# Diagonal masks on TensorE for two query tiles, x in separate loads, and new orders and banks in a one-layer block

**Trace summary.** One profiled execution on the slowest core, in us unless ns is written; L12 is line 12 of the kernel. 1 busy time (PEld: TensorE's weight loads), 2 busy tenths in 40 slices (PEclk: granted clock), 3 DMA queues, 4 the chain that ended last, 5 costly groups with the idle time before them and its releaser, 6 DMA issues.

```text
span 72.6 us, 1412 instructions; the slowest of 8 cores (72.0 to 72.6 us)
## 1 busy us (share of the span) xinstructions
PE 63.4 (87%) x393; PEld 40.1 (55%) x393; DVE 58.4 (80%) x227; ACT 52.7 (73%) x132; POOL 38.0 (52%) x81
## 2 busy tenths in 40 slices
PE   0989976799988999999779989999999999899970
PEld 0969754355664886462442276233372565788960
DVE  0157999899999999999998998576318999999920
ACT  2514679769966678999959996999998647366620
POOL 5607899864874869660954701791002127647300
PEclk9999999999999999999999999999999999999999
DMA  0795000000000000000000000000000000010021
GB/s 0 208 194 158 10 0 0 0 0 9 0 14 0 0 0 0 0 0 0 0 0 0 0 5 9 0 0 0 0 0 0 0 9 0 0 36 0 0 72 36
DMA packets 2503, 1.38 MB, mean 19 GB/s; under 512 B 320, under 2 KB 2496, under 8 KB 2496
## 3 DMA queue, kind: packets, MB, share of 16 engines
q1 hardware_dynamic: 2352, 1.23, 7.1%
q10 hardware_dynamic: 144, 0.07, 0.3%
HBM read 1.03 MB, written 0.26 MB: 18 GB/s over the span
## 4 chain that ended last, share of the span: by engine, by line
DVE 38%; PE 28%; issue 10%; ACT 9%; POOL 6%; DMA 5%; DVEq 0%; POOLq 0%; ACTq 0%
ACT probs L524 5%; DMA x<-x_in 5%; DVE h L635 4%; DVE psum L565 4%; PE psum L809 4%; PE psum L909 3%; DVE ht L591 3%; PE psum L967 3%; DVE ht L586 3%; PE psum L929 2%; POOL hq L338 2%; PE psum L955 2%; ACT L414 2%; DVE hq L597 2%; PE psum L839 2%
## 5 line engine op out<-in xcount | busy, mean ns | idle before, releaser
L524 ACT ACTIVATE probs<-psum 128x1024 f32<-128x1024 f32 x20 | 19.0, 1032 | 1.1 <-PE psum L955 1.0
L967 PE MATMUL psum<-probs,v_sb 128*32 128x512 f32 x80 | 10.2, 602 | 0.1
L809 PE MATMUL psum<-ident 128*128 128x128 f32 x38 | 8.3, 359 | 1.9 <-POOL ident L318 1.9
L345 POOL TENSOR_TENSOR rstd<-vareps,half 128x1 f32<-128x1 f32 x8 | 4.4, 550 | 10.5 <-ACT square L475 10.5
L392 POOL TENSOR_SCALAR_AFFINE_SELECT probs<-probs 128x1024 f32<-128x1024 f32 x6 | 6.8, 1144 | 4.0 <-ACT probs L524 4.0
L809 PEld LDWEIGHTS psum<-ident 128*128 128x128 f32 x38 | 7.3, 268 | 2.0 <-POOL ident L318 1.9
L863 PE MATMUL psum<-wT,xT 128*128 128x352 f32 (+2 forms) x20 | 6.5, 423 | 0.5 <-ACT xT L427 0.4
L955 PE MATMUL psum<-qT,kT 32*128 32x512 f32 x40 | 5.9, 490 | 0.5 <-DVE kT L602 0.2
L872 PE MATMUL psum<-wT,xT 128*128 128x352 f32 (+2 forms) x20 | 6.3, 412 | 0.1
L955 PEld LDWEIGHTS psum<-qT,kT 32*128 32x128 f32 x40 | 2.8, 181 | 5.9 <-ACT probs L524 2.5
L338 POOL TENSOR_TENSOR hq<-ht,hscale 128x352 f32<-128x352 f32 (+1 forms) x5 | 3.6, 711 | 4.0 <-DVE ht L591 4.0
(11 more groups left out here) (134 smaller groups left out, 161.7 us busy)
## 6 DMA issues: line engine op xcount, KB each, us to landing
out<-x_out SPq DMA_DIRECT2D x4, 64.0 KB, 1.6
wraw<-in_L_ffn_w_gate SPq DMA_DIRECT2D x1, 192.0 KB, 3.5
wraw<-in_L_ffn_w_up SPq DMA_DIRECT2D x1, 192.0 KB, 3.3
x<-x_in SPq DMA_DIRECT2D x1, 192.0 KB, 4.1
wraw<-in_L_ffn_w_down SPq DMA_DIRECT2D x1, 176.0 KB, 5.0
wqkv_sb<-in_L_attn_w_qkv SPq DMA_DIRECT2D x1, 96.0 KB, 4.8
x<-x_in ACTq DMA_DIRECT2D x1, 64.0 KB, 3.3
wo_sb<-in_L_attn_w_o SPq DMA_DIRECT2D x1, 64.0 KB, 4.2
```

Source lines behind the costliest of these rows:

```text
L524: act.activation(probs[:, at:at + PAIR * J * P], psum[:, first:first + PAIR * 512], ACT.Exp, scale=ATT_SCALE).then_inc(s_exp.of(n), 1)
L809: pe.matmul(bank(place, P), ident[:, :], ident[:, :], start=True, stop=True)
L967: ins = pe.matmul(bank(PV_BANK[t])[g * ROWS:(g + 1) * ROWS, :], cols(v_sb, kt * G + g, ROWS), group_probs(m, g), start=m == FIRST_STEP[t], ...
```

**Timings so far.**

| what | before |
|---|---|
| time, median of 3 runs | 74.69 us |
| time of the profiled execution | 74.32 us |
| its span, slowest core (core 3) | 72.6 us |
| spans of the eight cores | 72.0 to 72.6 us |
| PE busy | 63.4 us (87%), 393 matmuls |
| DVE busy | 58.4 us (80%) |
| ACT busy | 52.7 us (73%) |
| POOL busy | 38.0 us (52%) |
| chain that ended last | DVE 38%, PE 28%, issue 10%, ACT 9%, POOL 6%, DMA 5% |

**Task.**

```python
def fp4_quant_dequant(x):              # blocks of 16 along the last dimension
    scale = max(max|block| / 6, 1e-12)
    return round_to_fp4_grid(block / scale) * scale
def fp4_linear(x, w):
    return einsum('bsk,nk->bsn', fp4_quant_dequant(x), fp4_quant_dequant(w))
def ffn(x):                            # w_gate, w_up: (352, 128), w_down: (128, 352)
    return fp4_linear(silu(fp4_linear(x, w_gate)) * fp4_linear(x, w_up), w_down)
def attention(x):                      # 16 query heads of 8, 4 groups of keys and values, causal
    q, k, v = split(x @ w_qkv)
    q, k = rope(l2_norm(q)), rope(l2_norm(k))
    return (softmax(mask(q @ k.T * 8 ** -0.5)) @ v) @ w_o
x = x + 0.5 * ffn(layernorm(x))        # x: (8, 512, 128) float32
x = x + attention(layernorm(x))
x = x + 0.5 * ffn(layernorm(x))
```

**Patch.**

- Tile 1's diagonal masks go from GpSimd (after the exponential) to TensorE (ahead of the scores); tiles 2 and 3 stay on GpSimd, tile 0 on TensorE.
- The x tiles 1 to 3 are loaded by three transfers with a semaphore each, where one transfer with one semaphore brought all three.
- Some small steps have another engine. To GpSimd go `low_k(2)`, `rotate(2)`, `rotate(3)`, `back_x(5)`, `dequantise(qx, 4)`, `dequantise(qh, 2)` and `divide_blocks(qh, ...)` of pieces 4, 6 and 8, all from VectorE. To VectorE go `rotate(0)` and `dequantise(qx, 7)` from GpSimd, and `evac_k(0)`, `evac_v(2)`, `centre_wo`, `evac_o(1)`, `evac_pv(6)`, `evac_h(8)` and `evac_out(2)` from ScalarE. To ScalarE go `high_q(1)`, `evac_q(1)`, `evac_k(2)`, `evac_pv(2)` and `evac_out(0)`, from VectorE.
- The order of the calls on all four engines and the PSUM banks are new. The number and place of the `keep_clock` products (matmuls whose result nobody reads) change too.

```diff
-    SCORE_BANK = (4, 6, 4, 2, 0, 4, 6, 0, 4, 6, 0, 4, 6, 4, 6, 4, 2, 6, 4, 2)
+    SCORE_BANK = (0, 6, 2, 0, 2, 6, 2, 0, 6, 2, 0, 6, 0, 6, 0, 2, 0, 6, 0, 6)
...
-        s_sel = Signal("keys_hidden", "PPGGGGGG")
+        s_sel = Signal("keys_hidden", "PPPPGGGG")
-        s_hdiv = Signal("h_divided", "GGGGVGVGVG")
+        s_hdiv = Signal("h_divided", "G" * 10)
-        s_rot = Signal("rotated", "GGVV")
+        s_rot = Signal("rotated", "VGGG")
-        s_klo = Signal("k_low", "VVVV")
+        s_klo = Signal("k_low", "VVGV")
-        s_qTe = Signal("qT_evacuated", "AVVV")
+        s_qTe = Signal("qT_evacuated", "AAVV")
-        s_pve = Signal("pv_evacuated", "V-V-V-A")
+        s_pve = Signal("pv_evacuated", "V-A-V-V")
...
         def _(sp):
-            sp.dma_start(xd[:, 1:NT, :], xv[:, 1:NT, :]).then_inc(l_xrest, 16)
+            for t in range(1, NT):
+                sp.dma_start(cols(x, t, D), x_in[t * P:(t + 1) * P, :]).then_inc(l_x[t], 16)
...
         def _(pool):
+            def low_k(t):
+                pool.wait_ge(*s_khi.done(t))
+                pool.tensor_tensor(k_parts(t)[:, :, :, 1, :], twice(span(kn, t, G * HD)),
+                                  k_parts(t)[:, :, :, 0, :].bitcast(F32), ALU.subtract).then_inc(s_klo.of(t), 1)
...
-            rope_cos(1); rotate(1); root_a(2); rope_cos(2); rope_sin(2); root_a(3); rope_sin(3); hide_later(2)
-            hide_later(3); rope_cos(3); hide_later(4); hide_later(5); root_x(4); hide_later(6); root_x(5)
+            rope_cos(1); rope_sin(1); root_a(1); rotate(1); root_a(2); root_a(3); rope_sin(2); rope_cos(2)
+            rotate(2); low_k(2); rope_cos(3); rope_sin(3); rotate(3); hide_later(4); hide_later(5); root_x(4)
...
         def _(act):
-            square_a(3); exp(0); exp(1); exp(2); exp(3); exp(4); exp(5); exp(6); exp(7); exp(8); exp(9); exp(10)
-            exp(11); evac_o(1); square_x(4); exp(12); square_x(5); exp(13); magnify(qx, 4); magnify(qx, 5); exp(14)
-            exp(15); exp(16); exp(17); exp(18); exp(19); load_table(2, ACT.Silu); silu(4); square_x(6); evac_x(5)
+            square_a(3); square_qk(2); evac_q(0); high_k(1); high_q(1); evac_qk(3); square_qk(3); exp(0); evac_q(1)
+            exp(1); exp(2); exp(3); exp(4); evac_k(2); exp(5); exp(6); exp(7); evac_pv(2); exp(8); exp(9); exp(10)
+            exp(11); square_x(4); exp(12); magnify(qx, 4); exp(13); exp(14); exp(15); exp(16); exp(17); square_x(5)
+            exp(18); exp(19); magnify(qx, 5); square_x(6); load_table(2, ACT.Silu); magnify(qx, 6); silu(4)
...
         def _(pe):
-            transpose_k(1); transpose_q(1, s_v.done(2)); keep_clock(2, 3, s_kTe.done(1)); score(2, s_exp.done(0))
-            score(3); weigh(0); score(4, s_v.done(3), s_kn.done(2)); score(5, s_exp.done(2)); transpose_q(2)
+            hide_keys(1, s_kTe.done(0)); score(0); score(1); transpose_k(1); transpose_q(1)
+            hide_keys(2, s_sq.done(3), s_v.done(3), s_kTe.done(1)); hide_keys(3, s_exp.done(0)); score(2); score(3)
+            keep_clock(2, 4); weigh(0); score(4, s_exp.done(2)); score(5); transpose_q(2)
```

More of the change, by code:

```diff
@@ L49, in macaron_block @@
     FIRST = [first for first, count in TOGETHER.items() for _ in range(count)]
+    SQUARED_LATE = ()
     HALVED = ()
     RING = 8
[L55 to L70, removed]
-    SCORE_BANK = (4, 6, 4, 2, 0, 4, 6, 0, 4, 6, 0, 4, 6, 4, 6, 4, 2, 6, 4, 2)
-    PV_BANK = (6, 3, 0, 1)
-    PVT_BANK = (3, 3, 0, 2)
-    O_BANK = (2, 0, 7, 0)
+    W_BANK = (5, 5, 3)
+    WBIG_BANK = (2, 1, 0)
+    CW_BANK = (6,)
+    X0_BANK = (6, 4, 5, 3)
+    XC_BANK = (0, 0, 2, 3, 3, 5, 2, 5)
+    XBIG_BANK = (6, 4, 6, 1, 4, 3, 5, 7)
+    X_BANK = (7, 6, 7, 7, 7, 4, 6, 6)
+    G_BANK = (7, 4, 4, 7, 3, 6, 1, 5, 4, 0)
+    U_BANK = (2, 5, 0, 4, 1, 1, 0, 7, 6, 0)
+    HBIG_BANK = (3, 5, 2, 6, 2, 3, 1, 7, 4, 2)
+    H_BANK = (7, 5, 5, 4, 2, 1, 6, 7, 2, 4)
+    D_BANK = (1, 7, 6, 7, 3, 3, 1, 5)
+    P_BANK = (3, 1, 3, 2)
+    NORM_BANK = (0, 5, 5, 4)
+    K_BANK = (6, 3, 0, 2)
+    Q_BANK = (4, 4, 5, 4)
+    SCORE_BANK = (0, 6, 2, 0, 2, 6, 2, 0, 6, 2, 0, 6, 0, 6, 0, 2, 0, 6, 0, 6)
+    PV_BANK = (4, 5, 5, 4)
+    PVT_BANK = (4, 5, 4, 0)
+    O_BANK = (4, 6, 4, 3)
     with ExitStack() as ctx:
@@ L143, in macaron_block @@
                               for at in range(4))
-        l_x0, l_xrest, l_rope, l_wqkv, l_wo, l_gate, l_up, l_down, stored = (sem(n) for n in (
-            "x0_loaded", "xrest_loaded", "rope_loaded", "wqkv_loaded", "wo_loaded", "wgate_loaded", "wup_loaded",
+        l_rope, l_wqkv, l_wo, l_gate, l_up, l_down, stored = (sem(n) for n in (
+            "rope_loaded", "wqkv_loaded", "wo_loaded", "wgate_loaded", "wup_loaded",
             "wdown_loaded", "stored"))
+        l_x = [sem(f"x{t}_loaded") for t in range(NT)]
         w_padded, zeroed, ident_made, half_made, eps_made, hide_made, ident16_made, h_padded, v_ones, c_made = (sem(n) for n in (
@@ L578, in divide_blocks @@
                 dve.wait_ge(*q.s_inv.done(n))
-                if q is qx:
+                if q is qx and n not in SQUARED_LATE:
                     dve.wait_ge(*s_sqv.done(n))
@@ L764, in _ @@
[L764 to L767, removed]
-            code(qw, 2); block_max(qh, 1); round_sum(qh, 0); block_scale(qh, 1); code(qh, 0); hidden(2)
@@ L784, in _ @@
-            block_max(qx, 5, s_xdiv.done(4)); block_scale(qx, 5); block_inverse(qx, 5); divide_blocks(qx, 5)
-            round_sum(qx, 4); round_sum(qx, 5); code(qx, 4); code(qx, 5); back_x(5); dequantise(qx, 4); evac_pv(4)
-            evac_x(4); denominators(2); divide_o(2); evac_o(2); block_max(qx, 6); block_scale(qx, 6)
-            block_inverse(qx, 6); hidden(4); divide_blocks(qx, 6); block_max(qh, 4); block_scale(qh, 4)
-            round_sum(qx, 6); block_inverse(qh, 4); divide_blocks(qh, 4); code(qx, 6); denominators(3); divide_o(3)
@@ new lines, in _ @@
+            block_max(qx, 1); round_sum(qw, 1); block_scale(qx, 1); code(qx, 0); code(qw, 1)
+            block_max(qx, 2, s_xcode.done(0)); block_inverse(qx, 1); block_scale(qx, 2); block_max(qx, 3)
+            block_inverse(qx, 2); divide_blocks(qx, 1); block_scale(qx, 3); divide_blocks(qx, 2)
+            block_max(qw, 2, s_xdiv.done(1)); round_sum(qx, 1); round_sum(qx, 2); code(qx, 1); block_scale(qw, 2)
+            code(qx, 2); block_inverse(qx, 3); block_inverse(qw, 2); divide_blocks(qx, 3); hidden(0)
@@ new lines, in _ @@
+            block_max(qh, 0); round_sum(qx, 3); block_scale(qh, 0); code(qx, 3); block_inverse(qh, 0)
+            round_sum(qw, 2); hidden(1); code(qw, 2); block_max(qh, 1); round_sum(qh, 0); block_scale(qh, 1)
+            code(qh, 0); hidden(2); block_inverse(qh, 1); block_max(qh, 2); hidden(3); block_scale(qh, 2)
+            block_max(qh, 3); block_inverse(qh, 2); block_scale(qh, 3); block_inverse(qh, 3); round_sum(qh, 1)
+            code(qh, 1); dequantise(qh, 1); round_sum(qh, 2); code(qh, 2); sums_qk(0); round_sum(qh, 3)
@@ new lines, in _ @@
+            root_guess(2); evac_k(1); root_start(2); product_0(2); eps_a(2); root_curve_2(2); root_curve(2)
+            root_better(2); root_exact(2); norm_eps(2); inverse_qk(2); norm_q(2); norm_k(2); high_q(2); high_k(2)
+            low_q(2); evac_pv(0); eps_a(3); evac_q(2); denominators(0); divide_o(0); sums_qk(3, s_odiv.done(0))
+            root_guess(3); root_start(3); product_0(3); centre_wo(); root_curve(3); root_curve_2(3); root_better(3)
+            root_exact(3); norm_eps(3); inverse_qk(3); norm_q(3); norm_k(3); high_q(3); high_k(3); low_q(3)
@@ new lines, in _ @@
+            low_k(3); evac_o(0); denominators(1); divide_o(1); evac_q(3); evac_k(3); block_max(qx, 4, s_qTe.done(3))
+            block_scale(qx, 4); block_inverse(qx, 4); divide_blocks(qx, 4); round_sum(qx, 4); code(qx, 4)
+            evac_pv(4); evac_o(1); evac_x(4); denominators(2); divide_o(2); evac_o(2)
+            block_max(qx, 5, s_exp.done(15)); block_scale(qx, 5); block_inverse(qx, 5); divide_blocks(qx, 5)
+            block_max(qx, 6, s_xdiv.done(5)); block_scale(qx, 6); block_inverse(qx, 6); round_sum(qx, 5)
@@ new lines, in _ @@
+            code(qx, 5); divide_blocks(qx, 6); evac_pv(6); round_sum(qx, 6); code(qx, 6); hidden(4); denominators(3)
+            block_max(qh, 4); divide_o(3); block_scale(qh, 4); block_inverse(qh, 4); hidden(5)
+            block_max(qh, 5, s_oT.done(3), s_oTe.done(3)); block_max(qx, 7); block_scale(qh, 5); block_scale(qx, 7)
+            block_inverse(qh, 5); block_inverse(qx, 7); divide_blocks(qx, 7); hidden(6); round_sum(qx, 7)
+            block_max(qh, 6); code(qx, 7); block_scale(qh, 6); dequantise(qx, 7); block_inverse(qh, 6)
@@ new lines, in _ @@
+            round_sum(qh, 4); code(qh, 4); round_sum(qh, 5); code(qh, 5); round_sum(qh, 6); hidden(7); code(qh, 6)
+            block_max(qh, 7); hidden(8); hidden(9); block_scale(qh, 7); block_max(qh, 8); block_inverse(qh, 7)
+            block_scale(qh, 8); block_inverse(qh, 8); block_max(qh, 9, s_hTe.done(4)); block_scale(qh, 9)
```

(18 more changed lines are left out.)

146 lines of the change are left out of this document (51 added, 95 removed).

**Predicted.** Bounds: VectorE's small q and k steps up to the exponentials, then ScalarE until 53.4 us. Terms -0.8 (idle), -0.5 (start), +1.2 (evacuations), -0.6 (evac_pv(6)), -0.3 (tail steps) gave -1.0 us: 73.7 us, between 72.4 and 75.2 us.

**Outcome.** Run time went down by 0.8%.

| | before | after |
|---|---|---|
| time, median of 20 runs each | 74.70 us (74.16 to 75.47) | 74.00 us (73.73 to 74.39) |
| ratio, 95% interval | | 0.992 (0.990 to 0.994) |
| time and span of the profiled execution | 74.32 us, 72.6 us | 73.81 us, 72.1 us |
| spans of the eight cores | 72.0 to 72.6 us | 71.7 to 72.1 us |

The change makes the kernel 0.7 us faster, 0.8%. A ratio compares undisturbed runs alone, so it can differ a little from that of two medians. The fastest core gained 0.3 us and the slowest 0.5 us: the cores also came closer together, which nothing in the prediction had spoken of.

What follows compares the result with a forecast made beforehand.

Steps and rivals of the forecast that it cites:

- the three loads of x: Loads of x tiles 1 to 3 at the kernel's start: claimed to move nothing that ends late, counted as nothing.
- The start of the exponentials: ScalarE's exponentials start some 0.5 us sooner, as VectorE loses more steps between 28 and 42 us than it gets.
- the full stretch of ScalarE: 31.4 to 53.4 us, where 20 exponentials keep ScalarE busy for 19.0 of 22 us.
- +1.2 us of evacuations: ScalarE gets two 512-column evacuations, 0.60 us each, and one of 128, loses one of about 0.28 us: 1.2 us net.
- -0.8 us of idle time: ScalarE's idle 0.79 us before the seventh exponential, behind VectorE's kp subtraction stretched beside GpSimd's masks, goes away.
- The mask products: Four added on TensorE, 1.5 us, expected to fit where it waits for the first exponentials to free banks; counted as nothing.
- The tail: Behind the exponentials: -0.6 us for evac_pv(6) leaving ScalarE and -0.3 us for steps no longer stretched beside GpSimd.
- The way to the other side: Tail waits on GpSimd's divisions (0.79 against 0.53 us), ScalarE's added 1.2 us not hidden: 76.3 us; over 2% slower, chance 0.10.
- the collision of masks and VectorE: Beside a GpSimd mask pair from 34.52 us, VectorE's subtraction for kp took 1.11 us against 0.22 us.

**Why the prediction came out as it did.**

The kernel went from 74.70 to 74.00 us, ratio 0.992 (0.990 to 0.994). The forecast was 73.7 us, 1.0 us faster, within 72.4 to 75.2 us. Sign and range held, but that the total came out near is in part luck: a term counted as nothing gave a large part of the gain, and the others gave less than was forecast.

**The main cause that the runs isolate is the three loads of x, which the prediction had counted as nothing.** With them alone in the kernel before, it took 74.06 us where the kernel before took 74.49 us and the whole change 73.97 us beside it. Part of that is the TensorE clock, which fell on some core in 6 of 20 runs of the kernel before, in 1 of 9 with three loads and in none with the whole change; among the runs in which it fell on none, the kernel before took 74.26 us, the one with three loads 74.05 us and the whole change 73.94 us. With one load put back in the kernel after, where no clock fell, it took 74.67 us, and its ratio to the kernel before was 0.999 (0.996 to 1.002). So 0.2 of 0.3 us to 0.4 of 0.5 us in one comparison, and the whole gain in the other, hang on them. A single load of 192 KB landed 4.1 to 5.7 us after issue, each core differently, at 5.9 to 7.6 us; the last of three of 64 KB had landed by 6.9 us on every core of every profiled kernel. In the kernel before TensorE waited for tiles 1 to 3 of x on four of eight cores, with three loads alone on none. The slowest core sets the time, and over all runs of that comparison its span went from 72.8 to 72.3 us while the fastest core stayed at 72.0 us.

**The step that failed:** "The three x loads move nothing that ends late, since tile 1 was not transposed before 7.9 us." The transposes of the profiled core, which began at 7.70 us, came so late because tile 0's first copy was late there, at 4.65 us against 4.20 us on an undisturbed core, where they began at 7.17 us. So the room was not up to 7.9 but up to 7.2 us. In the profiled execution of the kernel before every single load had landed by 7.26 us, hardly too late; in that of the same kernel with only tile 1's masks moved, three cores had the transposes at 7.52 to 7.56 us and took 72.6 to 72.7 us, where two cores that had them at 7.17 us took 72.2 us. The kernel after, which takes these transposes at 6.56 to 6.82 us, has still less room: with one load a core had them at 7.60 us, and took 72.6 us where the quickest took 71.7 us. The longest core there, 73.1 us, was late by tile 0, whose copy came late on four cores (4.37 to 4.89 us). Tile 0 has a load of its own in every kernel, and in some executions with three loads its copy was late too (4.56 us on one core of the kernel after), so it is not shown that the single load delays it. The place of a step on one core was taken for its place in the program, and the spread of the cores' spans, 72.0 to 72.6 us, was not asked about.

**Everything else of the change** was forecast at -1.0 us and brought about -0.3 us on a core that neither a late x nor a fallen clock disturbs (span 72.0 and 71.7 us). Point by point:

- The start of the exponentials was forecast 0.5 us sooner and came 0.42 us sooner, so the size was right. The reason given was VectorE's lighter load; it was not tested by itself. One other piece was: with the centring of w_qkv and its copy on ScalarE put back to their old place the kernel took 74.21 us, against 74.00 and 73.97 us unchanged in other series, so 0.1 to 0.2 us hangs on that.
- In the full stretch of ScalarE, +1.2 us of evacuations and -0.8 us of idle time were forecast, +0.4 us in all. Up to the last exponential it was +0.04 us, so that was better than forecast. But up to the first silu behind them (the activation of the second feed-forward layer) it was +0.78 us, since three small steps were moved ahead of it, two before and one behind the load of its table, which the sum had not counted. The idle time itself fell less than the forecast 0.8 us: in the slowest cores from 1.1 to 0.8 us. Moving only tile 1's masks in the kernel before removed the wait of 0.79 us and made three of together 0.95 us, two of them behind mask products that stand ahead of the scores; that kernel took 74.52 us, ratio 0.998 (0.993 to 1.002). The mask products were counted as nothing and were not free there.
- The tail was forecast at -0.9 us (-0.6 for an evacuation off ScalarE, -0.3 for steps no longer stretched) and gave -0.66 us from the first silu to the end. The second silu is 1.2 us sooner and VectorE's last copy of an output tile 0.26 us. The -0.3 us had nothing to come from: behind 53.4 us no VectorE step of the kernel before ran over 0.03 us longer than the middle one of its kind.
- The way to the other side, GpSimd's divisions holding the tail for 76.3 us, did not come about: GpSimd is 1% of the chain after. Nor does TensorE limit the tail: with 0.88 us of its products left out of the last stage the kernel after took 73.78 us instead of 73.97 us.

**What the prediction did not see at all** is what the collision of masks and VectorE can cost. In the kernel before, in 30 of the 62 compared runs, at least one core had a mean granted clock of 0.977 and was about 1 us longer, which made such runs 0.5 to 0.6 us slower. A trace shows what came before it: a VectorE step of 0.22 us stretched to 1.12 us beside GpSimd's masks, TensorE busy for 0.35 of a microsecond, then the granted clock at 0.50, which is 1.2 GHz, for some 3 us. But other cores of the same execution had the same stretch and the same 0.35 and kept 1.00, so this is not enough for a fall, and what picks the core stays open. That GpSimd's masks are needed for it is better shown: none of 67 compared runs of five kernels with tile 1's masks on TensorE had such a core. With tile 1's masks back on GpSimd in the kernel after, it took 76.08 us, ratio 1.018 (1.012 to 1.024), with one core at 0.977 in every run; the new order leans on the masks being away. With the mask products left in TensorE's list as well, three of four runs still had it. Moving the masks alone in the kernel before left none of eight runs with such a core, where 21 of 29 runs of the kernel before beside them had one, but the time did not fall by an amount that can be resolved. How much of the 0.7 us is owed to the missing clock falls is not isolated. In the three series the kernel before would have had a median lower by 0.5, 0.2 and 0.1 us if only its runs without a fall are taken, an estimate of what they can be worth. The kernel before with three loads had one in one run of nine, against 6 of 20 of the kernel before beside it, and that is too few runs to tell whether the loads alone change how often it comes.

**What to carry to other kernels.**

On several cores, look at the span of every core before a part of the change is written off: a step that is early enough on one core can be late on another, and the slowest core is the time. Where the start of a kernel waits for data, try a load and a semaphore of its own for each tile that is used by itself, and read from several cores when it lands. Before a mask or another step is moved from GpSimd to TensorE, ask both what it stretches where it is and whether it stands ahead of work that the bottleneck waits for where it goes; and look at the granted clock of every core behind a stretched step, over several runs, as it fell there in only a part of them.

**What the runs showed of the hardware.**

One transfer of 192 KB took 4.1 to 5.7 us to land, with differences between cores of one run, and three of 64 KB issued one behind the other 3.3 to 4.6 us each, so that the last came sooner than the single one often did. The Trainium skill, page "DMA: Bandwidth & Descriptors", section "Rules for kernel authors", advises to coalesce many small transfers into a large one and says that under 64 KB one pays mostly overhead; each of the three is just that size. Here the measurement decides for three: 74.06 us against 74.49 us with one, eight cores loading at once and each tile wanted by itself. The same page, section "Latency and other measured facts", gives an HBM access latency of 0.2 us on average and 2 us at high load; the spread of 1.6 us would fit that, but no run here isolates it.

Ten identical products ahead of the first transposes took 2.34 us on one core and 1.34 us on another of the same execution, though the granted clock reads 1.00 in both. The timeline of the kernel before, core 0:

```profile
5.11 2.34 PE L809 MATMUL psum<-ident 128*128 128x128 f32 x10
```

And core 5:

```profile
5.12 1.34 PE L809 MATMUL psum<-ident 128*128 128x128 f32 x10
```

Both begin at the same time. On core 0 the products follow each other every 0.21 us, on core 5 every 0.11 us, and why is not shown. It matters for the spread of the cores: in the kernel before with three loads alone, the four cores where these products took 2.34 us began the transposes behind them at 7.24 to 7.25 us and had spans of 72.2 to 72.3 us, the other four began at 7.17 us and had 72.0 to 72.1 us. Nor had I expected that a stretched step of about 1 us can be followed by TensorE at 1.2 GHz for 3 us, on one core of several that had the same step, and only in a part of the runs of the same kernel.
